# Two fp32 and two fp32r blocks in the tensor engine's step, a ring of six banks, and x1's own statistics chain in a fused metaformer and mixture-of-experts layer

## The edit

PE's step: the value product now has the squared tile as the stationary operand and the weights as the moving one, so its result is token-major and the turn of gated_kv is gone. The recep product goes from fp32r in three matmuls of 512 columns to fp32 with four tiles of 128 columns, for which ACT writes an fp32 copy of z2 turned (z2_full). The turn of z1, recep, the turn of the output and the attention product now stand together between mix and the experts. The order of number formats in a step is fp32, fp32r, fp32, fp32r. The experts' products use six banks in turn, not four. Statistics: one bn_stats call takes two tiles with interleaved elements, and its even and odd moments serve as the two tiles' moments; x1 gets semaphores and a variance of its own. Gates: the top-two work comes ahead of the attention sum on DVE, its last two small operations between the sum and the following instructions. POOL: the join of x1 (add_tokens into weighted) moves from the start of the next step to the end of the step, and the power for the rows X, T0, T1 waits for experts_added of group s-6.

```diff
@@ banks @@
+RING = 6
...
-        expert_ring = [bank[2], bank[7], bank[5], bank[6]]
+        expert_ring = [*hidden, value, att]
...
@@ tensor engine, step @@
                         wait_weighted(pe, s - 5, 4)
-                    else:
-                        wait_for(pe, gated_kv_ready, s - 4)
-                for j in range(HB):
+                for t in range(TILES):
                     g = s - 3
                     if live(g):
-                        last = pe.matmul(value[:], wvalue[:, j, :], squared[:, j, :], start=(j == 0), stop=(j == HB - 1))
-                        if j == HB - 1:
+                        for j in range(HB):
+                            last = pe.matmul(value[:, t * C:(t + 1) * C], squared[:, j, t * P:(t + 1) * P], wvalue[:, j, :],
+                                             start=(j == 0), stop=(j == HB - 1))
+                        if t == TILES - 1:
                             last.then_inc(value_done, 1)
                     g = s - 4
-                    if j == Z3_TURN and live(g):
+                    if t == Z3_TURN and live(g):
                         wait_for(pe, z3_ready, g)
-                        wait_for(pe, relu_ready, s - 3, HB)
+                        if live(s - 5):
+                            wait_weighted(pe, s - 5, 6)
+                        else:
+                            wait_for(pe, relu_ready, s - 3, HB)
                         turn(hidden[0], lambda t: z3[:, t, :], z3_turned)
                     g = s - 2
-                    if j == Z2_TURN and live(g):
+                    if t == Z2_TURN and live(g):
                         wait_for(pe, z2_ready, g)
                         wait_for(pe, gate_ready, s - 3)
                         turn(turn_a, lambda t: z2[:, t, :], z2_turned)
...
                 g = s - 4
                 if live(g):
                     wait_for(pe, z3_lo_ready, g)
-                    wait_for(pe, relu_ready, s - 3, HB)
+                    if live(s - 5):
+                        wait_weighted(pe, s - 5, 7)
+                    else:
+                        wait_for(pe, relu_ready, s - 3, HB)
                     for t in range(TILES):
                         tok, both_parts = slice(t * P, (t + 1) * P), hidden[1][:, t * 2 * E:(t + 1) * 2 * E]
...
-                g = s - 1
-                if live(g):
-                    wait_for(pe, z1_ready, g)
-                    wait_first(pe, (weighted_ready, s - 5, CHUNKS - 1, 0), (relu_ready, s - 3, HB, 0))
-                    turn(hidden[3], lambda t: z1[:, t, :], z1_turned)
                 wait_for(pe, z2_lo_ready, s - 2)
                 for j in range(HB):
                     g = s - 2
...
-                        elif j == 2 and live(s - 5):
-                            wait_weighted(pe, s - 5, 6)
-                        elif j == 3:
-                            wait_first(pe, (silu_ready, s - 1, 1, 0), (relu_ready, s - 3, HB, 0))
+                        elif live(s - 5):
+                            wait_weighted(pe, s - 5, j)
+                        else:
+                            wait_for(pe, relu_ready, s - 3, HB)
                         cut = slice(j * P, (j + 1) * P)
                         split_product(hidden[j][:], mix_hi[:, cut], mix_lo[:, cut], z2_hi[:], z2_lo[:]).then_inc(key_done, 1)
-                    g = s - 3
-                    if j == GATED_TURN and live(g):
-                        wait_for(pe, gated_kv_ready, g)
-                        wait_for(pe, z2_lo_ready, s - 2)
-                        turn(turn_a, lambda t: gated_kv[:, t * P:(t + 1) * P], gated_turned)
+                g = s - 1
+                if live(g):
+                    wait_for(pe, z1_ready, g)
+                    wait_for(pe, gated_kv_ready, s - 3)
+                    turn(value, lambda t: z1[:, t, :], z1_turned)
+                g = s - 2
+                if live(g):
+                    wait_for(pe, z2_full_ready, g)
+                    for t in range(TILES):
+                        tok = slice(t * P, (t + 1) * P)
+                        last = pe.matmul(turn_a[:, t * C:(t + 1) * C], z2_full[:, tok], full[:, HID:], start=True, stop=True)
+                    last.then_inc(recep_done, 1)
+                place = s - 7
+                g = y_group(place)
+                if live(place):
...
+                        wait_for(pe, y_sum_ready, g, 16)
+                        wait_first(pe, (x_tok_ready, s + 1, 1, 0), (y_ready, place - 1, 1, 0))
+                        slot = g % UNROLL if isinstance(g, int) else (q - 7) % UNROLL
+                        turn(turn_b, lambda t: weighted[:, slot, 0, t * P:(t + 1) * P], y_turned)
                 g = s - 1
                 if live(g):
...
-                g = s - 2
-                if live(g):
-                    wait_for(pe, x1_ready, s - 3)
-                    split_product(turn_a[:], mix_hi[:, HID:], mix_lo[:, HID:], z2_hi[:], z2_lo[:]).then_inc(recep_done, 1)
-                for c in range(CHUNKS):
-                    g = s - 4
-                    if live(g):
+                g = s - 4
+                if live(g):
+                    for c in range(CHUNKS):
                         t, h = divmod(c, 2)
-                        if c == 0:
-                            wait_first(pe, (gated_kv_ready, s - 3, 1, 0), (weighted_ready, g - 1, CHUNKS - 1, 0))
-                        elif c == 1:
+                        if c == 1:
+                            wait_first(pe, (relu_ready, s - 2, HB, c + 1 - HB), (logit_parts_ready, g, 1, 0))
+                        elif c < HB and live(s - 2):
+                            wait_for(pe, relu_ready, s - 2, HB, c + 1 - HB)
+                        elif c == 4:
+                            wait_first(pe, (silu_ready, s - 1, 1, 0), (gated_kv_ready, s - 3, 1, 0), (weighted_ready, g - 1, CHUNKS - 1, 0))
+                        elif c == 5:
                             wait_first(pe, (t1_ready, s - 1, 1, 0), (weighted_ready, g - 1, CHUNKS - 1, 0))
-                        elif c < 4:
-                            wait_first(pe, (relu_ready, s - 2, HB, c + 1 - HB), (logits_ready, g, 1, 0))
-                        else:
-                            wait_weighted(pe, g, c - 4)
+                        elif c >= RING:
+                            wait_weighted(pe, g, c - RING)
                         tok, cut = slice(t * P, (t + 1) * P), slice(h * TOKENS, (h + 1) * TOKENS)
-                        split_product(expert_ring[c % 4][:], z3_hi[:, tok], z3_lo[:, tok], exp_hi[:, cut], exp_lo[:, cut]
+                        split_product(expert_ring[c % RING][:], z3_hi[:, tok], z3_lo[:, tok], exp_hi[:, cut], exp_lo[:, cut]
                                       ).then_inc(experts_done, 1)
...
@@ scalar engine, step @@
-                g = s - 1
-                if live(g):
-                    wait_for(act, z1_turned, g)
-                    wait_for(act, att_done, g - 1)
-                    act.activation(silu[:], hidden[3][:], ACT.Silu, bias=b1_col, scale=g1_col).then_inc(silu_ready, 1)
+                g = s - 2
+                if live(g):
+                    wait_for(act, z2_lo_ready, g)
+                    act.activation(z2_full[:], turn_a[:], ACT.Identity, bias=1.0).then_inc(z2_full_ready, 1)
                 for j in range(HB + 1):
+                    g = s - 1
+                    if j == HB - 1 and live(g):
+                        wait_for(act, z1_turned, g)
+                        wait_for(act, att_done, g - 1)
+                        act.activation(silu[:], value[:], ACT.Silu, bias=b1_col, scale=g1_col).then_inc(silu_ready, 1)
+                    g = s - 4
+                    if j == HB - 1 and live(g):
+                        wait_for(act, logit_gap_ready, g)
+                        act.activation(gap_tanh[:], logit_gap[:], ACT.Tanh, scale=0.5).then_inc(gap_tanh_ready, 1)
                     g = s - 2
                     if live(g):
                         if j < HB:
...
+                g = s - 7
+                if live(g):
+                    wait_for(act, y_turned, g)
+                    if live(g - 2):
+                        act.wait_ge(y_stored[1 - k], load_count(g - 2, 1 - k))
+                    act.activation(y_out[:, 1 - k, :], turn_b[:], ACT.Copy).then_inc(y_ready, 1)
...
-                    normalise(z2, t1[:, (q - 1) % UNROLL], T1, z2_ready, range(TILES // 2))
+                    normalise(z2, t1[:, (q - 1) % UNROLL], T1, z2_ready)
                 g = s + 2
                 if live(g):
                     wait_for(act, x_turned, g)
                     wait_for(act, carried_ready, g - UNROLL, 16)
                     act.activation(x_tok[:, (q + 2) % UNROLL], tiled(turn_b), ACT.Copy).then_inc(x_tok_ready, 1)
-                g = s - 1
-                if live(g):
-                    normalise(z2, t1[:, (q - 1) % UNROLL], T1, z2_ready, range(TILES // 2, TILES))
...
@@ vector engine @@
-            def tile_statistics(src, row, tiles=range(TILES)):
```

(152 more changed lines are left out.)

23 lines of the change are left out of this document (7 added, 16 removed).

## What the kernel has to compute

```python
def _block(x, ...):                                  # called on LN over channels of x
    t = _ln(x as tokens, ln0_g, ln0_b)
    y1 = _ln(t, ln1_g, ln1_b)
    t = t + (sigmoid(y1) * y1) @ W_out.T             # attention-like sum
    y2 = _ln(t, ln2_g, ln2_b)
    wht = y2 @ W_whiten.T
    k = square(relu(wht @ W_key.T))                  # 512 hidden
    kv = k @ W_value.T
    r = sigmoid(wht @ W_recep.T)
    return t + r * kv
out1 = _block(img); out2 = transposed(_block(img transposed))
x = x + out1 + out2
t = tokens of x
z = layer_norm(t)
p = softmax(z @ router_w + router_b)                 # 8 experts, top 2, renormalised
t = t + sum over the 2 chosen e of p_e * (z @ expert_w[e] + expert_b[e])
```

## Baseline

| what | value |
|---|---|
| median of three runs | 2258.67 us (2258.54 to 2260.32) |
| the profiled execution | 2256.05 us, span 2254.2 us |
| PE busy, share of the span | 2212.6 us, 98% |
| DVE busy | 1998.2 us, 89% |
| ACT busy | 1722.6 us, 76% |
| POOL busy | 1087.6 us, 48% |
| accumulating DMA queue | 297.84 MB, 69.8% of 16 engines' span |
| chain that ended last | PE 96%, DVE 2%, ACT 1% |
| granted PE clock, mean | 0.995 of full speed |

### One profiled run, no edit

The page is one execution under the profiler, slowest core; times in us unless marked ns, Lnnn a source line. Parts: engine busy times, 40 slices in busy tenths (PEclk is TensorE's granted clock), DMA queues, the critical chain, the costliest instruction groups (busy, mean ns, idle before and its releaser), DMA issues.

```text
span 2254.2 us, 44838 instructions
## 1 busy us (share of the span) xinstructions
PE 2212.6 (98%) x11220; PEld 1676.0 (74%) x11220; DVE 1998.2 (89%) x8234; ACT 1722.6 (76%) x3970; POOL 1087.6 (48%) x1426
## 2 busy tenths in 40 slices
PE   4999999999999999999999999999999999999998
PEld 3677777777777777777777777777777777777776
DVE  5789989999998998999999899899999989989986
ACT  3777777777777777777777777777777777777774
POOL 2345445544544554554454454455445445445543
PEclk8999999999999999999999999999999999999999
DMA  2387887888788788788878878878887887888886
GB/s 64 72 163 159 171 173 165 167 174 168 162 176 171 162 172 173 165 166 174 169 162 175 171 161 172 173 166 166 175 167 162 175 172 161 172 172 166 166 163 145
DMA packets 131207, 366.80 MB, mean 163 GB/s; under 512 B 15075, under 2 KB 17379, under 8 KB 115044
## 3 DMA queue, kind: packets, MB, share of 16 engines
q0 software_dynamic: 91008, 297.84, 69.8%
q1 hardware_dynamic: 40164, 68.58, 8.7%
HBM read 35.01 MB, written 33.55 MB: 30 GB/s over the span
## 4 chain that ended last, share of the span: by engine, by line
PE 96%; DVE 2%; ACT 1%; POOL 0%; issue 0%; DMA 0%; SPq 0%; DVEq 0%; POOLq 0%; ACTq 0%
PE bank L411 19%; PE bank L346 18%; PE bank L347 17%; PE bank L348 17%; PE bank L380 15%; PE bank L479 5%; PE bank L435 2%; PE bank L434 2%; DVE bn L680 0%; PE bank L387 0%; DVE weighted L846 0%; ACT z L529 0%; POOL rstd L916 0%; DMA wout<-in_w_out_t 0%; DVE t L800 0%
## 5 line engine op out<-in xcount | busy, mean ns | idle before, releaser
L846 DVE TENSOR_TENSOR weighted<-bank,gates 128x512 f32<-128x512 f32 x896 | 579.3, 687 | 9.2 <-PE bank L348 0.8
L529 ACT ACTIVATE z<-t,shift,rstd 128x128 f32<-128x128 f32 x1024 | 432.4, 483 | 122.2 <-POOL shift L919 122.2
L411 PE MATMUL bank<-squared,wvalue 128*128 128x512 f32 x1024 | 505.4, 596 | 0.3 <-ACT squared L571 0.3
L906 POOL TENSOR_TENSOR rstd<-var_eps,minus_half 128x4 f32<-128x4 f32 x128 | 132.1, 1032 | 727.7 <-DVE var_eps L710 727.7
L870 POOL DMA_DIRECT2D weighted<-weighted x378 | 435.3, 1153 | 2.7 <-issue 1.8
L346 PE MATMUL bank<-exp_hi,z_hi 128*128 128x512 f32 x1024 | 417.9, 408 | 1.6 <-DVE weighted L846 1.6
L348 PE MATMUL bank<-exp_hi,z_lo 128*128 128x512 f32 x1024 | 405.9, 396 | 0.0
L347 PE MATMUL bank<-exp_lo,z_hi 128*128 128x512 f32 x1024 | 405.2, 396 | 0.0
L566 ACT ACTIVATE relu<-bank 128x512 f32<-128x512 f32 x512 | 304.6, 595 | 72.5 <-PE bank L348 72.5
L571 ACT ACTIVATE squared<-relu 128x512 f32<-128x512 f32 x512 | 308.6, 632 | 0.0
L916 POOL TENSOR_TENSOR rstd<-var_eps,minus_half 128x12 f32<-128x12 f32 (+1 forms) x129 | 290.4, 2251 | 30.6 <-DVE var_eps L710 24.1
(11 more groups left out here) (106 smaller groups left out, 4092.0 us busy)
## 6 DMA issues: line engine op xcount, KB each, us to landing
weighted<-weighted POOLq DMA_DIRECT2D x126, 1024.0 KB, 10.4
weighted<-weighted POOLq DMA_DIRECT2D x126, 512.0 KB, 5.3
x_in<-in_x SPq DMA_DIRECT2D x128, 256.0 KB, 4.8
t<-x_tok POOLq DMA_DIRECT2D x128, 256.0 KB, 7.3
out<-y_out SPq DMA_DIRECT2D x128, 256.0 KB, 2.0
weighted<-weighted POOLq DMA_DIRECT2D x126, 256.0 KB, 8.0
weighted<-x POOLq DMA_DIRECT2D x126, 256.0 KB, 5.9
raw_exp<-in_expert_w SPq DMA_DIRECT2D x1, 512.0 KB
```

The costliest lines, as they stand in the source:

```text
L411: last = pe.matmul(value[:], wvalue[:, j, :], squared[:, j, :], start=(j == 0), stop=(j == HB - 1))
L529: last = act.activation(dst[:, t, :], src[:, t, :], ACT.Identity, bias=shift[:, row, t:t + 1], scale=rstd[:, row, t:t + 1])
L846: dve.tensor_tensor(weighted[:, q, h * HALF:(h + 1) * HALF, t * C:(t + 1) * C], tiled(expert_ring[c % 4]), gates[:, t, h * HALF:(h + 1) * ...
```

## On the chip

New time over old: 1.0409, so slower.

The changed kernel took 2350.24 us (2345.76 to 2357.83, four runs) against 2258.61 us (2256.66 to 2260.32, four runs): ratio 1.0409, 95% interval 1.038 to 1.0439. It is slower by 92 us. Its profiled execution took 2352.28 us, with a span of 2350.5 us.

What follows compares the result with a forecast made beforehand. PE was taken to bound the kernel (98% busy); 0.36 + 0.27 - 0.12 = 0.51 us a step, 65 us in all, gave about 2194 us; some 0.1 us a step lost to a ring made it 2207 us, between 2185 and 2262.

Steps and rivals of the forecast that it cites:

- whether the others still keep up with it: Second half of the premise: besides what leaves PE's sequence, it counts if other engines keep pace; some 0.1 us a step lost.
- x1's power done early: On DVE ahead of z2's turn: named with half as many statistics instructions as paying for less PE work after the attention product.
- The feared ring: Power, quarter sums, tokens' sums, experts' sums: about 17 us; strongest way to be slower, limiting at about 17.7 us, near 2300 us.
- the prediction's 0.1 us a step: Loss allowed for the ring of power and sums, about 17 us, being close to PE's new step of 16.8 us.
- the step feared, 17.7 us: Slower case: the ring of DMA landings limits the step at about 17.7 us, z2 comes late at PE, ending near 2300 us.
- its 16.8 us after the change: PE's new step as forecast, from about 17.3 us before and a saving of 0.51 us.
- 0.51 us a step: Total saving on PE: 0.36 us (gated_kv turn) plus 0.27 us (format entries) less 0.12 us (recep); 65 us in all.
- Each entry from fp32 into fp32r costs 0.09 us: On PE: an fp32r product after fp32 work takes 0.32 against 0.23 us; five entries become two, saving 0.27 us a step.

## Afterwards

### Why the prediction was wrong

**Main cause of the measured outcome.** The forecast was 2207 us, 52 us faster than before; the kernel became 92 us slower. The x1 sum was moved ahead of the copy of the router's parts on the vector engine. That engine took its operations in program order: the router's last product had started at 1213.43 us and takes 0.25 us, yet the copy of it started only at 1214.69 us, behind the x1 sum. The second key block on the tensor engine (the second quarter of the hidden product) needs the bank that this copy empties. And the x1 sum waits for the join of the group four steps back, the accumulating transfer of 256 KB that adds that group's x1 into `weighted`; the sum starts when the join has landed, 9.5 us after the start of the power that precedes it (GpSimd's 1/sqrt over three rows of statistics). So a ring closes from power through join, x1 sum, router's copy, key blocks, attention product and statistics to the next power. It takes 17.7 us, where the kernel before took 17.07 us a step. With only the copy put ahead of the x1 sum the kernel took 2278.3 us instead of 2350.2 us: 72 of the 92 us.

It was the order and not a later transfer: in the kernel before, the join landed almost as late, 9.26 us after the power's start (changed kernel 9.55 us, means of 80 steps). But there the copy started at 8.07 us, ahead of the x1 sum at 9.82 us, and between 200 and 2200 us no x1 sum waited for a transfer; in the changed kernel 113 of 113 did, 60.8 us in all.

**Its two parts.** With the join adding a constant tile, so that the x1 sum had no transfer to wait for while all traffic stayed, the time was 2302.5 us: the landing costs 48 us. The x1 sum's place alone costs 53 us, from there to the 2249.2 us of the kernel with the copy first and with the power freed from its wait for the experts' sums. (The two kernels differ in that wait too, but in the first the chain runs through the tensor engine and the x1 sum and not through the power.) The starts on the tensor engine account for both. Steps are from the turns of x_in between 800 and 1000 us, gaps are means between 300 and 2000 us:

| kernel | step, us | second key block starts after the last matmul of the first, us | its first matmul to the next start, us |
|---|---|---|---|
| as changed | 17.72 | 0.94 | 0.34 |
| join adds a constant tile, x1 sum does not wait for it | 17.32 | 0.54 | 0.34 |
| join issued ahead of the quarters' sum | 17.41 | 0.63 | 0.34 |
| copy first, and the power freed | 16.92 | 0.24 | 0.23 |

From the last row to the first, the gap grows by 0.70 us and the time behind it by 0.10 us; together they are the step's 0.80 us. The kernel before had the same wait for the join, but behind the copy and behind the top logits. What the tensor engine needed from behind it was the bank of the recep product (the gate), and that product started 1.8 us after the x1 sum had ended (1205.20 + 0.69 to 1207.71 us).

**The step that failed: "whether the others still keep up with it".** The prediction answered this for the power and the experts' sums only, took 0.1 us a step off for that ring, and put the x1 sum's new place at nothing; it even counted "x1's power done early" as relief. I did not ask what the in-order queue behind the moved x1 sum had to deliver and to whom. The diff shows the sum with its three waits directly above the copy; the kernel before started that copy at 1203.47 us and the x1 sum at 1205.20 us in the same step. This term measured 0.80 us a step (17.72 against 16.92 us).

**The feared ring was real and second in rank.** The prediction named a ring of power, quarters' sum (an accumulating transfer of 512 KB), tokens' sums and experts' sum (one of 256 KB), put it at about 17 us, and called it the strongest way to be slower. With the copy put ahead of the x1 sum, the chain showed it: the turns seen took 16.7 to 17.6 us, the step 17.21 us on average, and the power waited last for a transfer in 120 steps. The tensor engine then waited 0.2 us a step for the low part of z2, as the prediction had it. With the power's wait for the experts' sums moved to the join as well, the time fell from 2278.3 to 2249.2 us, so this ring costs 29 us when it is alone. The whole outcome is then 72 us for the x1 sum's place, plus 29 us for this ring, less 9 us that the kernel gains on the one before, which is the 92 us.

Moving only the power's wait in the changed kernel gave 2332.2 us, 18 us less, although the power had waited last for the variances there in 126 steps and for a transfer in 2. So the order of the two edits matters: the x1 sum's place is worth 72 us with that wait in and 83 us without it. That the prediction's 0.1 us a step is near the 0.11 us of this run (17.72 to 17.61) is chance, since it was meant for a ring that did not bind there; where it did bind, it cost 0.29 us (17.21 to 16.92). Chance too is that the step feared, 17.7 us, is the one measured: the other ring made it.

The prediction also took the step before as 17.3 us, which matches the tensor engine's busy time over 128 (2212.6 us / 128); by the starts it was 17.07 us. So its 16.8 us after the change should have been 16.56 us by its own terms, a ring of 17 us would have cost 0.4 us and not 0.1 us, and steps of 17.7 us would have ended near 2340 us and not near 2300 us.

**The gain on the tensor engine was mis-sized.** I forecast 0.51 us a step; with the copy first and the power freed from its wait, so that neither ring bound, the step went from 17.07 to 16.92 us, that is 0.15 us. By the starts of instructions in one step, before and in that kernel: the turn of gated_kv gives 0.36 us as forecast. The key blocks give 0.06 us (2.95 to 2.89). Value and router together cost 0.13 us more (4.25 to 4.38), where I had put nothing: eight short fp32 matmul instructions (128 columns) follow each other in 0.89 us, 0.111 us each, and two long ones (512 columns) take 0.86 us, 0.1075 us for 128 columns. Recep costs 0.11 us more (0.79 to 0.90), the attention product 0.06 us more (0.81 to 0.87), the turn of z1 0.02 us more and the turn of the output 0.02 us less; the two turns between the value products take 0.03 us less (0.91 to 0.88), and the experts take 5.70 us in both. The sum is 0.15 us saved.

**"Each entry from fp32 into fp32r costs 0.09 us" was a wrong reading.** The 0.32 us in place of 0.23 us also appears in the first key block of the changed kernel, which follows the router's matmuls, and those are fp32r already; and it appears (0.33 us) after a wait. It goes with a long matmul behind short ones or behind a pause, not with a change of format. The likely reason is the load of the stationary tile (128x128, 0.19 us by the profile). In the changed kernel the load for the first long matmul began at 1213.51 us, 0.03 us before that matmul's recorded start; the load for the third began at 1213.86 us, 0.23 us before its matmul. The Trainium skill, "TensorE: Matmul & The Clock Gate", section "Step-by-step: what each phase is for", says that the next tile's weights load while this tile's matmul runs; the 0.23 us between long matmuls, each with such a load, agrees, and the extra 0.09 us behind short ones would be the part that sticks out. No run here varied the load alone, and the short matmuls have loads of 0.19 us too and still start every 0.111 us, so the price stays unexplained in part. So sorting the step into blocks of one format was worth little: four long fp32r matmuls stood behind short ones before, and two do now. Of those two savings, one came with the removed turn.

**What was right.** The tensor engine bounded the kernel before, the vector engine had less to do (busy 1998.2 to 1934.6 us), and the sign of the change in the tensor engine's own work was right too: with the copy first and the power freed from its wait the kernel is 0.5% faster than before (ratio 0.9948, interval 0.9929 to 0.9966), and its chain is 96% the tensor engine's. The experts' products in six banks took the same 5.70 us as in four, so the wider ring of banks shows no gain of its own.

### What to carry to other kernels

When an operation moves up in an in-order queue, list its waits and then everything queued behind it: the moved operation lends its slowest wait to all of them, and the instruction that suffers may be a small copy (0.22 us here) that frees a bank for the busiest engine. Where a step is near the limit of its main engine, follow each wait on a transfer once around the loop and add up the lengths; if the sum is near the step, the order of two small instructions decides between hidden and binding. Value a removed wait and a removed instruction separately, since here 72 us hung on an order and only 0.15 us a step, 19 us over 128 steps, on the work saved.

### What the runs showed of the hardware that was not expected

- A transfer that is issued 1.3 us later can land at the same time. The join was issued 3.12 or 4.44 us after the power's start, and the x1 sum that it released began 9.53 and 9.54 us after it; issued ahead of the 512 KB transfer and not behind it, the join landed in 3.3 us instead of 6.4 us.
- A bn_stats over 256 interleaved elements (two tiles, read across) takes 0.43 us against 0.28 us for 128 contiguous ones. By starts, two calls take about 0.69 us and four took about 0.79 us for the same 512 elements, so the pairing saved about 0.1 us. No call over 256 contiguous elements was run beside it, so what the strided read costs is not shown.
- Fp32 matmul instructions of 128 columns with a new stationary tile each came out only 3% slower per column than those of 512 columns (0.111 against 0.1075 us for 128 columns), although the profile counts 193 ns for a weight load.
